# Taps of eight channels from one product and a mask, and four Toeplitz loads on ScalarE's queue

### What is the reference?

```python
x = x + attn_a(layernorm(x))   # shift mix, norm, two products, a scan over positions, output product
x = x + ffn(layernorm(x))      # one of 8 experts for each position, picked by position alone
x = x + attn_b(layernorm(x))   # long convolution, gelu, gated product, norm
x = x + ffn(layernorm(x))
# attn_b, the part that the change touches: H = 128 channels, N = 64 modes, L = 256 positions
dtA = A * exp(log_dt)[:, None]
Ct = C * (exp(dtA) - 1.0) / A
K = 2.0 * einsum('hn,hnl->hl', Ct, exp(dtA[:, :, None] * arange(L))).real   # the taps
y = causal_convolution(x, K) + x * D
y = gelu(y) @ W_out + b_out
# ffn
y_all = einsum('bsd,tod->bsto', x, W) + b
out = take y_all at idx[s]
```

### What was edited?

A table's rows now stand channel by channel (`h r` in place of `r h`), so that eight channels of 16 columns make one 128 x 128 operand. One matmul multiplies the eight with each other; of its 8 x 8 blocks only those on the diagonal are wanted. VectorE multiplies the 512 columns of a bank by a mask that holds KSCALE on the diagonal and sums over the eight, which leaves the taps with channel-of-eight and a in the 128 partitions. The products stand in steps 8 and 9, the tables one step earlier than before, and so do the powers. The taps are stored by eight DMAs, ahead of all quad stores in SyncE's queue. ScalarE issues the loads of Toeplitz groups 0 to 3 at the end of step 10; SyncE issues those from 4 on. ScalarE's wait for all quads ahead of the u stage becomes one for each chunk's team. The skip vector D is loaded by eight small DMAs on GpSimd's queue.

```diff
+    c[:, C_MASK:C_MASK + 8] = KSCALE * (np.arange(P)[:, None] // TAP == np.arange(8)[None, :])
     return c
...
-E_STEP = 5
+E_STEP = 4
 W_STEP = CHUNKS + 4 - QUADS // 2
...
-        modes_t = [carve(D * TAP).rearrange("p (r h) -> p r h", r=TAP) for _ in range(2)]
...
+        modes_t = [carve(D * TAP).rearrange("p (h r) -> p h r", r=TAP) for _ in range(2)]
...
+        masked = carve(D * TAP // 4).rearrange("p (g c r) -> p g c r", c=8, r=TAP)
+        taps = taps[:, 0:D // 8 * TAP].rearrange("p (g r) -> p g r", r=TAP)
+        taps_hl = carve(D // 8 * TAP).bitcast(F16).rearrange("p (g r c) -> p g r c", r=TAP, c=2)
...
+        def load_toeplitz(queue, g):
+
+            if g >= TSLOTS:
+                queue.wait_ge(s["conv_half"], 2 * (g - TSLOTS + 1))
+            rows = bass.AP(tap_dram, g * GROUP * 2 * (P + S), [[2, P], [2 * (P + S), GROUP], [1, 2 * S]])
+            queue.dma_start(toep[g % TSLOTS].rearrange("p h l c -> p h (l c)"), rows).then_inc(toep_loaded[g % TSLOTS], 16)
...
             sp.wait_ge(s["taps_zero"], 1)
             sp.dma_start(tap_dram[:, S:P + S, :].rearrange("h l c -> h (l c)"),
                          zeros).then_inc(s["taps_stored"], 16)
-            for n in range(QUADS):
+            sp.wait_ge(s["taps_split"], 1)
+            for ch in range(8):
+                rows = bass.AP(tap_dram, ch * 2 * (P + S), [[2 * TAP, TAP], [8 * 2 * (P + S), D // 8], [1, 2 * TAP]])
+                sp.dma_start(rows, taps_hl[ch * TAP:(ch + 1) * TAP, :, :, :].rearrange("p g r c -> p g (r c)")).then_inc(s["taps_stored"], 16)
+            for n in range(2 * QUADS):
                 store_quad(n)
 
-            sp.wait_ge(s["taps_split"], 4)
-            sp.dma_start(tap_dram[:, 0:S, :].rearrange("h (a r) c -> a h (r c)", r=TAP),
-                         taps_hl[0:TAP, :, :, :].rearrange("p h r c -> p h (r c)")).then_inc(s["taps_stored"], 16)
-            for n in range(QUADS, 2 * QUADS):
-                store_quad(n)
-            sp.wait_ge(s["taps_stored"], 16 * 2)
-            for g in range(GROUPS):
-                if g == 2:
+            for g in range(TSLOTS - SHARED, GROUPS):
+                if g == TSLOTS - SHARED:
 
                     sp.wait_ge(y_back[0][TEAMS - 1], 16 * HALVES)
-                load_toeplitz(g)
+                    sp.wait_ge(s["quad_done"], TEAMS * QUADS)
+                load_toeplitz(sp, g)
             for n in range(TEAMS * QUADS, 2 * TEAMS * QUADS):
                 store_quad(n)
             ov = out.rearrange("b (f p) d -> b f p d", p=P).rearrange("(c e) f p d -> c p (e f) d", e=PAIR)
...
                 if W_STEP <= i:
                     quad_evac(2 * (i - W_STEP))
+                if i == CHUNKS + 2:
+                    act.wait_ge(s["taps_stored"], 16 * 9)
+                    for g in range(TSLOTS - SHARED):
+                        load_toeplitz(act, g)
             for n in range(QUADS, 2 * QUADS, 2):
                 quad_evac(n)
-            act.wait_ge(s["quad_done"], TEAMS * QUADS)
             for i in range(CHUNKS + 1):
                 if i < CHUNKS:
...
+                    act.wait_ge(s["quad_done"], (1 + PAIR * c // TEAM) * QUADS)
                     nc.scalar.activation(u_hi[:, PAIR * c:PAIR * c + PAIR, :, :],
...
+            for ch in range(8):
+                pool.dma_start(skip[ch * TAP + TAP - 1:(ch + 1) * TAP, :], D_skip.rearrange("(g c) -> c g", c=8)[ch:ch + 1, :],
+                               allow_slow_non_contiguous=True).then_inc(s["skip_loaded"], 16)
...
             for i in range(CHUNKS + 3):
-                if i >= 2:
+                if i >= 1:
...
 
-            def split_taps(k):
-
-                per = D // 4
+            def pick_taps(k):
+
+                dve.wait_ge(s["taps_mm"], k + 1)
+                mask = con[:, C_MASK:C_MASK + 8].unsqueeze(1).unsqueeze(3).to_broadcast([P, 4, 8, TAP])
+                i = tt(masked[:, :, :, :], bank[k % 2][:, :].rearrange("p (g c r) -> p g c r", c=8, r=TAP), mask, ALU.mult)
+                i.then_inc(s["taps_evac"], 1)
                 dve.wait_ge(s["taps_evac"], k + 1)
-                ch = slice(per * k, per * k + per)
-                link(tt(taps[0:TAP, ch, TAP - 1], taps[0:TAP, ch, TAP - 1], skip[:, ch], ALU.add))
-                high, low = (taps_hl[0:TAP, ch, :, c] for c in range(2))
-                link(nc.vector.tensor_copy(high, taps[0:TAP, ch, :]))
-                tt(low, taps[0:TAP, ch, :], high, ALU.subtract).then_inc(s["taps_split"], 1)
+                link(nc.vector.tensor_reduce(taps[:, 4 * k:4 * k + 4, :], masked[:, :, :, :].rearrange("p g c r -> p g r c"), AXX, ALU.add))
+
+            def split_taps():
+
+                dve.wait_ge(s["skip_loaded"], 16 * 8)
+                link(stt(taps[:, :, TAP - 1], skip[:, :], KSCALE, taps[:, :, TAP - 1], ALU.mult, ALU.add))
+                high, low = (taps_hl[:, :, :, c] for c in range(2))
+                link(nc.vector.tensor_copy(high, taps[:, :, :]))
+                tt(low, taps[:, :, :], high, ALU.subtract).then_inc(s["taps_split"], 1)
 
...
-                if 2 <= i <= 5:
-                    extend(i + 2, 2 ** (i - 2))
+                if 1 <= i <= 4:
+                    extend(i + 3, 2 ** (i - 1))
...
-                    split_taps(2 * (i - CHUNKS - 2))
-                    split_taps(2 * (i - CHUNKS - 2) + 1)
+                if i == CHUNKS + 1:
+                    pick_taps(0)
+                    pick_taps(1)
                 if W_STEP <= i:
                     quad_evac(2 * (i - W_STEP) + 1)
+                if i == CHUNKS + 1:
+                    pick_taps(2)
+                    pick_taps(3)
+                    split_taps()
                 if i == 0:
                     rest_of_modes()
...
                     pe.wait_ge(s["taps_evac"], k - 1)
-                for j in range(32):
-                    ch = 32 * k + j
-                    o = bank[k % 2][0:TAP, j * TAP:(j + 1) * TAP]
-                    i = mm(o, modes_t[1][:, :, ch], modes_t[0][:, :, ch], start=True, stop=True)
+                for j in range(4):
+                    stationary, moving = (modes_t[t][:, 8 * (4 * k + j):8 * (4 * k + j) + 8, :].rearrange("p h r -> p (h r)") for t in (1, 0))
+                    i = mm(bank[k % 2][:, j * P:(j + 1) * P], stationary, moving, start=True, stop=True)
                 i.then_inc(s["taps_mm"], 1)
...
-                if i >= CHUNKS + 2:
-                    tap_products(2 * (i - CHUNKS - 2))
-                    tap_products(2 * (i - CHUNKS - 2) + 1)
...
                 if W_STEP <= i:
                     quad(2 * (i - W_STEP))
                     quad(2 * (i - W_STEP) + 1)
                     if i - 3 < CHUNKS:
                         permute(i - 3)
+                if CHUNKS <= i < CHUNKS + 2:
+                    tap_products(2 * (i - CHUNKS))
+                    tap_products(2 * (i - CHUNKS) + 1)
```

More of the change, by code:

```diff
@@ L58 @@
 C_POW = C_BEFORE + P
-C_ALL = C_POW + 8
+C_MASK = C_POW + 8
+C_ALL = C_MASK + 8
 def constants():
@@ L136, in build @@
         kbias, netf, eps1, eps4, mhalf = (col[:, i:i + 1] for i in range(5, 10))
-        skip = sb("skip", [TAP, D])
+        skip = sb("skip", [P, D // 8])
         onehot = sb("onehot", [P, HALVES, ROUTES])
@@ L198, in build @@
         tmp = carve(4 * 8 * N).rearrange("p (k m n) -> p k m n", k=4, n=N)
-        modes_t = [carve(D * TAP).rearrange("p (r h) -> p r h", r=TAP) for _ in range(2)]
-        room = [v.rearrange("p r h -> p (r h)")[:, 8 * N * k:8 * N * (k + 1)].rearrange("p (k n) -> p k n", n=N) for v in modes_t for k in range(4)]
+        modes_t = [carve(D * TAP).rearrange("p (h r) -> p h r", r=TAP) for _ in range(2)]
+        room = [v.rearrange("p h r -> p (h r)")[:, 8 * N * k:8 * N * (k + 1)].rearrange("p (k n) -> p k n", n=N) for v in modes_t for k in range(4)]
         re8, ang8, turns8, sin8, cos8, exp8 = room[:6]
-        z8 = modes_t[1].rearrange("p r h -> p (r h)")[:, 2 * 8 * N:4 * 8 * N].rearrange("p (k c n) -> p k c n", c=2, n=N)
+        z8 = modes_t[1].rearrange("p h r -> p (h r)")[:, 2 * 8 * N:4 * 8 * N].rearrange("p (k c n) -> p k c n", c=2, n=N)
         taps = carve(D * TAP)
         tmp_dve = taps[:, 0:4 * 8 * N].rearrange("p (k m n) -> p k m n", k=4, n=N)
-        taps = taps.rearrange("p (h r) -> p h r", r=TAP)
-        taps_hl = carve(D * TAP).bitcast(F16).rearrange("p (h r c) -> p h r c", r=TAP, c=2)
+        masked = carve(D * TAP // 4).rearrange("p (g c r) -> p g c r", c=8, r=TAP)
+        taps = taps[:, 0:D // 8 * TAP].rearrange("p (g r) -> p g r", r=TAP)
+        taps_hl = carve(D // 8 * TAP).bitcast(F16).rearrange("p (g r c) -> p g r c", r=TAP, c=2)
         zeros = carve(GROUPS * GROUP).bitcast(F16)
@@ L227, in build @@
                  "ln4_stats ln4_rstd ln4_nmr squares_ready n4_ready u_hi_done u_ready beta_added conv_half summed gelu_done "
-                 "ln6_rstd tr5 evac5 w_done glu_tanh ln5_stats ln5_rstd brow_set y5_made y5_scaled x3_done "
```

(25 more changed lines are left out.)

### What did one profiled run look like?

One profiled execution on the slowest core, in us unless ns is written; L12 is line 12 of the kernel. 1 busy time (PEld: TensorE's weight loads), 2 busy tenths in 40 slices (PEclk: granted clock), 3 DMA queues, 4 the chain that ended last, 5 costly groups with the idle time before them and its releaser, 6 DMA issues.

```text
span 300.0 us, 4242 instructions
## 1 busy us (share of the span) xinstructions
PE 172.4 (57%) x1336; PEld 129.3 (43%) x1336; DVE 203.3 (68%) x687; ACT 131.7 (44%) x321; POOL 102.2 (34%) x114
## 2 busy tenths in 40 slices
PE   0110475677384888999700006974899579997000
PEld 0110342333142555889700006964788346777000
DVE  1989789999998476444248767971157868856145
ACT  2740365673838887422208794151244413223000
POOL 7064026769525421100202005900048800544210
PEclk9999999997867799977965555997599959999755
DMA  6920000211000000220799999997000000046786
GB/s 165 287 56 1 0 1 19 60 56 52 26 2 0 1 1 0 72 72 2 126 348 349 353 349 349 347 349 237 2 0 0 1 0 0 10 132 181 222 247 173
DMA packets 47253, 34.87 MB, mean 116 GB/s; under 512 B 4968, under 2 KB 46064, under 8 KB 47232
## 3 DMA queue, kind: packets, MB, share of 16 engines
q1 hardware_dynamic: 45136, 30.22, 33.9%
q0 software_dynamic: 1376, 4.26, 4.8%
q10 hardware_dynamic: 720, 0.13, 0.2%
HBM read 24.78 MB, written 8.32 MB: 110 GB/s over the span
## 4 chain that ended last, share of the span: by engine, by line
PE 35%; DVE 20%; DMA 18%; ACT 17%; issue 7%; POOL 1%; ACTq 1%; DVEq 0%; POOLq 0%
PE bank L1006 9%; PE bank L1020 6%; DMA toep<-tap_dram 6%; ACT xn L353 5%; PE bank L1144 5%; DMA toep<-y_dram,slot_i 4%; DMA y_dram<-y_quad 4%; PE bank L1048 3%; DVE stat L651 3%; ACT shared L353 3%; DMA z<-y_dram,slot_i 2%; PE bank L984 2%; DMA toep<-in_L_attn_b_C_im 2%; PE bank L1134 2%; ACT shared L378 1%
## 5 line engine op out<-in xcount | busy, mean ns | idle before, releaser
L1119 PE MATMUL bank<-x_sorted,toep 128*128 128x64 f16 x96 | 17.3, 222 | 40.5 <-DVE x_sorted L907 34.7
L594 POOL TENSOR_TENSOR X<-X,bias_nat 128x512 f32<-128x512 f32 x16 | 21.4, 1345 | 43.1 <-DVE X L943 19.2
L651 DVE BATCH_NORM_STATS2 stat<-X 128x6 f32<-128x128 f32 x128 | 27.6, 277 | 4.9 <-DMA X<-in_L_attn_a_x 4.3
L1119 PEld LDWEIGHTS bank<-x_sorted,toep 128*128 128x128 f16 x96 | 10.1, 105 | 40.9 <-DVE x_sorted L907 34.9
L347 ACT ACTIVATE rstd<-mv,col 128x4 f32<-128x4 f32 x32 | 9.3, 291 | 41.4 <-DVE mv L654 40.3
L1020 PE MATMUL bank<-w_sorted,x_sorted 128*128 128x128 f32 x184 | 25.7, 299 | 1.6 <-DVE x_sorted L802 1.4
L1006 PE MATMUL bank<-perm,X 128*128 128x368 f32 x64 | 23.4, 527 | 5.3 <-issue 5.3
L1006 PE MATMUL bank<-perm,shared 128*128 128x368 f32 x64 | 26.2, 562 | 0.0
L1020 PEld LDWEIGHTS bank<-w_sorted,x_sorted 128*128 128x128 f32 x184 | 24.5, 211 | 3.4 <-ACT x_sorted L385 1.6
L565 POOL TENSOR_TENSOR mixd<-shared 128x256 f32<-128x256 f32 x8 | 5.9, 741 | 45.3 <-ACT shared L353 45.3
L1006 PEld LDWEIGHTS bank<-perm,shared 128*128 128x128 f32 x64 | 15.2, 239 | 13.2 <-issue 9.5
(11 more groups left out here) (208 smaller groups left out, 512.4 us busy)
## 6 DMA issues: line engine op xcount, KB each, us to landing
toep<-tap_dram SPq DMA_DIRECT2D x6, 2048.0 KB, 17.5
y_dram<-y_quad SPq DMA_DIRECT2D x20, 256.0 KB, 2.6
shared<-tap_dram SPq DMA_DIRECT2D x2, 2048.0 KB, 19.2
X<-in_L_attn_a_x SPq DMA_DIRECT2D x8, 256.0 KB, 5.3
out_y<-X SPq DMA_DIRECT2D x8, 256.0 KB, 3.5
w_sorted<-wT SPq DMA_DIRECT2D x23, 64.0 KB, 1.9
y_dram<-y_quad SPq DMA_DIRECT2D x4, 192.0 KB, 2.9
shared<-in_L_ffn_W SPq DMA_DIRECT2D x1, 512.0 KB, 6.6
```

The source lines that it names most:

```text
L594: tt(xv, xv, bias_nat[:, :, :].unsqueeze(1).to_broadcast([P, PAIR, HALVES, D]), ALU.add).then_inc(s["biased"], 1)
L651: i = nc.vector.bn_stats(stat[which - 1][:, c, q, :], src[:, q, :])
L1119: mm(o, near[:, :, 0], u, start=True, stop=False)
```

### How fast was the old version?

| what | us |
|---|---|
| median of 3 executions (298.09 to 300.8) | 299.95 |
| the profiled execution's own time | 301.94 |
| its span | 300.0 |
| TensorE busy (share of the span) | 172.4 (57%) |
| VectorE busy | 203.3 (68%) |
| ScalarE busy | 131.7 (44%) |
| mean DMA rate from 150 to 195 us | 349 GB/s |
| tap store issued at | 143.60 |
| first addition of gathered rows to a chunk at | 154.82 |
| first matmul of the convolution at | 182.95 |
| last half of the convolution summed at | 213.34 |

### What was predicted before the run?

TensorE, then the DMA engines, were taken to bound the kernel where the change acts. u comes 9 us late and 5 come back in the convolution, so 4 us are lost: 304 us predicted, range 294 to 310.

### What happened to the run time?

The kernel now needs 3.1% more time.

The changed kernel takes 308.52 us (307.44 to 310.87, 10 runs) against 300.38 us (296.95 to 301.7, 10 runs) for the kernel before: a ratio of 1.031, with a 95% interval of 1.026 to 1.035. It is slower by 8.1 us; the forecast was 304 us.

What follows compares the result with a forecast made beforehand.

Steps and rivals of the forecast that it cites:

- the products would shrink from 10 us to 2: Tap products on TensorE: 16 matmuls of 128 columns take 2.02 us, so 8 of 10 us leave TensorE.
- the taps be stored by 134.5: Step 9: about 6 us of VectorE picking and splitting, taps at about 128.5, their eight stores landed at about 134.5.
- the queue would hold ScalarE for 17 to 18 us: ScalarE issuing four 2 MB groups at the transfers' rate, held until about 152 before last sorting evacuation and quad 4.
- the evacuation and store of quad 4 would take about 4 us: After ScalarE's hold: about 4 us, then the gather's 0.93 us of issue and 7.04 of transfer.
- team one is back at about 164.5: End of team one's first gather: about 164.5 us instead of 154.8.
- u would be late by 9 us: u stage: four chunks' 16.3 us plus four more at 2.7 make 27.2, u ready at about 191.7.
- 5 us come back in the convolution: Convolution with groups already loaded: sixteen halves 23 us plus about 2 for the start, ending about 217 instead of 213.3.
- The other side: Issues do not hold ScalarE: u 6 to 8 us forward, groups 20 earlier, about 291 us; over 1% faster given 0.24.

### Why was the prediction right in direction and short in size?

**The cause.** The kernel is 8.1 us slower because the Toeplitz loads of groups 0 to 3 were put on ScalarE's queue beside the quad stores. With only that undone, the four loads issued by SyncE behind the quad stores and the new products kept, the kernel took 290.55 us: 18.0 us less than the changed kernel and 9.6 less than the one before. So the change is two changes, one worth 9.6 us of gain and one that costs 18.0. (The first is everything but the place of the loads; which share of it the products have was not measured, nor were the old products run with the loads on ScalarE.) The 18.0 have two parts, which show in the time of the first addition of gathered rows, 151.09 us with the loads behind the stores and 170.90 in the changed kernel: ScalarE stood 15.94 us issuing the loads (a hold of 15.47 us without loads made 13.9 of the 19.8 us), and the store that the gather then waited for took 7.3 us beside them instead of 2.2.

**That the products would shrink from 10 us to 2 and the taps be stored by 134.5: roughly right.** The sixteen products take 3.9 us. The trace before gave 2.02 us for sixteen records of such matmuls, and the forecast took these for sixteen products, but each float32 product is two records here: half of the old products, 64 of them, stand there as 128. The taps' last store landed at 136.76, since a bank's mask and sum took 1.7 us of VectorE. That the four issues began 2.3 us later and took 1.6 us less than forecast nearly cancelled.

**That the queue would hold ScalarE for 17 to 18 us, until about 152: right as a mechanism and near in size, from a row that was misread.** The forecast took 18.04 us of SyncE in the trace before for four 2 MB issues. Those four took 8.96 us; 9.1 us between the second and the third were SyncE's wait for a gather. What bears out the reason that it gave, that the issues go in at the rate of the transfers, are the three that SyncE made from 167.03 us on behind another one: 5.41, 6.07 and 5.91 us, where 2 MB at that stretch's 348 GB/s would take 6.0 (an estimate from bytes and rate). ScalarE, with four in a row and no wait, was held 15.94 us, until 152.72. That 18.04 lay so near was luck. The forecast also had it that ScalarE's next work, the last sorting evacuation and quad 4, is what the first gather waits for, and that held. When ScalarE was held for 15.47 us by small copies (one run), with the loads late and none beside the quads, the gathered rows were first added at 165.02 us, against 151.09 with ScalarE free. The Trainium skill, "DMA: Bandwidth & Descriptors", section "Issuing engines are not separate DMA queues", says that DMAs of different issuing engines run on the same 16 DMA engines and interleave, and that spreading the issues saves only the sequencer's time, "which is usually small relative to the DMA itself". The first half the trace bears out: a store that SyncE issued took 7.3 us beside loads that ScalarE had issued, and 2.2 without them. On the second it differs: here the issuing of four loads took 15.94 us of ScalarE, about half of the 30.1 us from the first issue to the last landing.

**That the evacuation and store of quad 4 would take about 4 us, so that team one is back at about 164.5: the step that failed.** From ScalarE's return to the gather's issue 9.9 us passed (152.72 to 162.64), and the rows were added at 170.90. The 4 us stand as if the DMA engines were free; with ScalarE held as long and no load beside the quads it was 4.9. The store that the gather waited for last, quad 5's, issued right behind quad 4's, was put in when the last two of the loads were still running, at 380 GB/s, and took 7.31 us; without loads it took 2.2 to 2.3. That is 5 of the 6.4 us by which team one was later than forecast; another 0.7 is ScalarE's later return. The forecast had the loads in the queue for the hold, and left them out for the store.

**That u would be late by 9 us: mis-sized by the same term.** It was 14.6 us late, 197.47 for 182.91. The chunks' own pace was right, 26.6 us for eight where 27.2 were put down.

**That 5 us come back in the convolution, which no longer waits for loads: right in kind.** Sixteen halves and the slow start took 23.9 us from the complete u, for 25 forecast, where the kernel before took 30.4; 6.5 us came back. The convolution ended 8.1 us late, for 4 forecast. The profiled spans differ by 5.8 us only, since behind the convolution the one after is 2.3 us shorter. The two profiled executions lie 1.0 us below and 1.6 us above the medians of their kernels, so these 2.3 us are not put down to the change; the granted clock over the 27 us behind the convolution was 1.00 in the one and 0.92 in the other.

**The other side, that the shorter products bring u forward if nothing is held: right as a mechanism, and the loads' place is its condition.** With the loads behind the stores u was complete at 177.66, 5.2 us earlier than before, and the loads started at 146.00, 8.4 earlier; the convolution, still waiting for its last groups there, ended 9.8 us earlier. But freeing ScalarE alone, while the loads stay beside the stores, brings nothing: issued by GpSimd at the same time, they left ScalarE free, and the kernel took 307.1 us, for a quad store then took 10.1 us to land in the median instead of 2.5. The forecast's 291 us, for loads that start 20 us earlier and hold nothing, thus needed a second condition, that the stores are not slowed. That the kernel with the loads behind the stores took 290.55 us is no proof of that number, for its loads started only 8.4 us earlier.

### What carries over to other kernels?

A transfer put early into a shared set of DMA engines is not free because its buffers are: ask which small stores of the critical chain it will run beside, and put it behind them if it has slack. Issue several large loads in a row only from an engine with no work on the chain, for four issues of 2 MB held ScalarE for 15.94 us. Before the length of a row of issues is taken for their cost, look whether a wait stands in it: half of SyncE's 18.04 us was one. And when two edits come together, time them apart: here one gained 9.6 us and the other cost 18.0.

### What did the runs show of the hardware?

- The hold grows with what is already in the queue: of four issues of 2 MB on a queue with no loads before them, the first took 0.39 us, the second 3.83, the third 6.36 and the fourth 5.27. Two such issues held ScalarE for 4.35 us. In the kernel before SyncE's first two took 3.15 us together, and three in the middle of the stream 5.41, 6.07 and 5.91, near the 6.0 us that 2 MB would take at the 348 GB/s of that stretch (an estimate from bytes and rate).
- GpSimd was through the same four issues in 4.68 us, but the two indirect loads that it issued behind them took 12.7 and 12.8 us to land, where they took 5.3 and 6.9 with the loads behind the stores.
- One and the same 192 KB store took 2.2 to 2.3 us with no load beside it, 7.3 to 7.4 with two loads of 2 MB in flight, and 14.0 with four.
- The same loads streamed at two rates, about 349 and about 385 GB/s, and changed between them within one execution. The kernel before had 347 to 350 from 170 to 205 us; the one with the loads behind the stores had 384 to 403 from 155 to 175, and 347 from 180 to 185. No run here says why.

The rate in the kernel before and in the one with the loads behind the stores (stretch, its length, busy time and count of TensorE, its weight loads, VectorE, ScalarE and GpSimd, then the granted clock, the share of the DMA engines and GB/s):

```profile
175.00:180.00 5.00, 0.00 (x0) 0.00 (x0) 2.81 (x14) 4.90 (x13) 0.00 (x0) 0.50 1.10 349
```

```profile
170.00:175.00 5.00, 0.00 (x0) 0.00 (x0) 2.82 (x13) 4.91 (x13) 0.00 (x0) 0.50 1.08 384
180.00:185.00 5.00, 5.00 (x118) 5.00 (x115) 4.90 (x4) 0.00 (x0) 5.00 (x5) 0.82 1.09 347
```
